# Zero-padded queries in an attention tile, and a reordered first LayerNorm with its stores moved

**Profiler page.** One profiled execution on the slowest core, in us unless ns is written; L12 is line 12 of the kernel. 1 busy time (PEld: TensorE's weight loads), 2 busy tenths in 40 slices (PEclk: granted clock), 3 DMA queues, 4 the chain that ended last, 5 costly groups with the idle time before them and its releaser, 6 DMA issues. The chain is left out here.

```text
span 3106.6 us, 44906 instructions; the slowest of 8 cores (2988.3 to 3106.6 us)
## 1 busy us (share of the span) xinstructions
PE 2613.6 (84%) x14178; PEld 1240.0 (40%) x14258; DVE 1449.4 (47%) x2711; ACT 1216.5 (39%) x1783; POOL 367.5 (12%) x461
## 2 busy tenths in 40 slices
PE   6899897998832677776999999977777699999996
PEld 2433332333210333333555555433333355555542
DVE  1433221221037665656734443366556573444357
ACT  1547665886612355554211111125555431111133
POOL 3000000000000000005300110110000541111022
PEclk9999998998565888888999999998889799999998
DMA  9212113102054100005022220110000405722002
GB/s 145 56 54 70 37 57 59 52 18 55 10 154 158 47 11 6 6 5 82 1 31 31 42 35 10 32 24 11 6 6 5 82 1 77 121 42 35 1 35 103
DMA packets 102312, 140.71 MB, mean 45 GB/s; under 512 B 7822, under 2 KB 80064, under 8 KB 101956
## 3 DMA queue, kind: packets, MB, share of 16 engines
q0 software_dynamic: 53600, 69.25, 13.9%
q1 hardware_dynamic: 48484, 68.53, 7.2%
HBM read 164.85 MB, written 34.40 MB: 64 GB/s over the span
## 5 line engine op out<-in xcount | busy, mean ns | idle before, releaser
L812 ACT ACTIVATE EA_ex<-psAll 128x1024 bf16<-128x1024 f32 (+4 forms) x600 | 450.2, 767 | 215.6 <-PE psAll L728 113.5
L1809 ACT ACTIVATE EF_gl<-psAll,pvc 128x427 bf16<-128x427 f32 (+1 forms) x264 | 163.2, 618 | 930.7 <-PE psAll L1754 930.6
L1894 DVE SCALAR_TENSOR_TENSOR EF_h<-psAll,pvc,EF_gl 128x427 bf16<-128x427 f32 (+1 forms) x264 | 175.0, 663 | 596.6 <-ACT EF_gl L1809 575.5
L1374 ACT ACTIVATE EL_ex<-psAll,bias_l 128x768 bf16<-128x768 f32 (+2 forms) x256 | 213.0, 853 | 150.3 <-PE psAll L1312 149.0
L728 PE MATMUL psAll<-EA_Q,EA_K 64*128 64x512 bf16 (+6 forms) x1200 | 207.4, 341 | 72.7 <-ACT EA_ex L812 65.9
L1880 DVE TENSOR_TENSOR EX<-EX,psAll 128x427 f32<-128x427 f32 x480 | 262.8, 591 | 4.2 <-PE psAll L1732 3.7
L1751 PE MATMUL psAll<-EXB,EWA 128*128 128x427 bf16 x1056 | 215.9, 348 | 35.4 <-POOL EXB L1651 35.4
L1276 PE MATMUL psAll<-EXB,EWA 128*128 128x384 bf16 (+1 forms) x896 | 188.6, 375 | 55.0 <-ACT EL_rs L1363 23.6
L1732 PE MATMUL psAll<-EF_h,EF_WB 128*128 128x427 bf16 (+1 forms) x1056 | 228.9, 346 | 0.5 <-DVE EF_h L1894 0.5
L1754 PE MATMUL psAll<-EXB,EWA 128*128 128x427 bf16 x1056 | 216.0, 348 | 0.0
L1732 PE MATMUL psAll<-EF_h,EWA 128*128 128x427 bf16 x1056 | 214.5, 345 | 0.0
(11 more groups left out here) (156 smaller groups left out, 3404.5 us busy)
## 6 DMA issues: line engine op xcount, KB each, us to landing
EWA<-w POOLq DMA_DIRECT2D x54, 256.0 KB, 8.7
EL_r<-rspill SPq DMA_DIRECT2D x24, 427.0 KB, 5.9
x0spill<-EX SPq DMA_DIRECT2D x6, 1708.0 KB, 11.2
EX<-x0spill POOLq DMA_DIRECT2D x6, 1708.0 KB, 12.5
y<-EX SPq DMA_DIRECT2D x12, 854.0 KB, 4.1
EF_WB<-w POOLq DMA_DIRECT2D x36, 256.0 KB, 15.9
EA_xr<-xk SPq DMA_DIRECT2D x24, 256.0 KB, 3.2
EA_rd<-denspill SPq DMA_DIRECT2D x48, 128.0 KB, 2.9
```

What stands on the lines that cost most here:

```text
L812: a.activation(out=ex[n % NEX][:, :, lo:w], in_=B.ps[:, 2 * (n % 2):2 * (n % 2) + 2, lo:w], func=AF.Exp, scale=0.125).then_inc(exp_d, 1)
L1374: a.activation(out=ex[k % NEX][:, :, 0:w], in_=pset(ev, w), func=AF.Exp, scale=8.0, bias=B.bias[:]).then_inc(exd, 1)
L1809: a.activation(out=gl[n % 2][0:cw, 0:w], in_=B.bank(2 + n % 2)[0:cw, 0:w], func=AF.Gelu, bias=B.pcol(l, PV_B1G, c0 // 128)[0:cw, :]).then_ ...
L1894: v.scalar_tensor_tensor(out=h2[i % 2][0:cw, k, 0:w], in0=B.bank(n % 2)[0:cw, 0:w], scalar=B.pcol(l, PV_B1A, c0 // 128)[0:cw, :], in1=gl[n ...
```

**Old kernel.**

| what | value |
|---|---|
| profiled execution | 3108.38 us; span of the core shown (6) 3106.6 us |
| spans, even cores 0, 2, 4, 6 | 3106.2, 3104.2, 3104.7, 3106.6 us, clock 0.903 to 0.908 |
| spans, odd cores 1, 3, 5, 7 | 2988.3, 2989.3, 2990.9, 2994.4 us, clock 0.925 to 0.926 |
| busy on core 6 | PE 84%, DVE 47%, ACT 39%, POOL 12% |
| last query tile, only scores and values | about 750 to 847 us |
| first LayerNorm, first load to last second cast | 875.7 to 1014.9 us |
| next stage's first instruction, first residual addition | 1019.8 us, 1106.1 us |
| stores of x0 | 6 of 1708 KB, median 11.2 us from issue to landing |
| GpSimd cast of 128x854, float32 to bfloat16 (feed-forward stage) | 903 ns |

**Computes.**

```python
# x: (4, 4096, 1024) float32
Q, K, V = heads(x @ W_q.T), heads(x @ W_k.T), heads(x @ W_v.T)      # 16 heads of 64
attn = softmax(where(causal, Q @ K.T * 64 ** -0.5, -inf))
x0 = layernorm(x + merge(attn @ V) @ W_o.T)
y = x0
for l in range(2):
    h = shift_token(y)                        # half of the channels come from the row before
    q, k, v = heads8(h @ wqkv[l])             # l2norm, scales, rotary
    y = y + local_attention(q, k, v) @ wo[l]  # windows of 512, one look-back window
    h = layernorm(shift_token(y)) * lng[l] + lnb[l]
    a, g = split(h @ w1[l] + b1[l])           # 1024 -> 2 x 2730
    y = y + (a * gelu(g)) @ w2[l] + b2[l]
return layernorm(x0 + y)
```

**Change tried.** In the last query tile of the even cores each query column is laid out twice, once with the lower and once with the upper 64 rows set to zero, and each score matmul then contracts over all 128 rows of K. In the first LayerNorm the loads have a semaphore for each quarter; the squares have two buffers and are made for the next tile after this tile's reciprocal root; VectorE casts the next tile after this tile's subtraction instead of ahead of its statistics; the second cast moves from VectorE to GpSimd, two channel groups in one instruction; the stores of x0 go from SyncE, one after each tile, to ScalarE after its last tile; and the wait for them moves from the end of the stage to the first residual addition of the local attention and to the re-reading of x0 in the last stage.

```diff
+        self.padded = len(self.AT) - 1 if self.AT[-1][3] <= 288 else -1
+        self.QC = max(self.QW, 2 * self.AT[-1][3] if self.padded > 0 else 0)
...
                     for side in range(2):
+                        if t == R.padded:
+                            mm = pe.matmul(B.bank(2 * (n % 2) + side)[:, lo:w],
+                                           K[:, hp, kb * 128:(kb + 1) * 128],
+                                           Q[:, hp, side * w + lo:side * w + w],
+                                           start=True, stop=not diag)
+                            continue
...
+                    elif kind == "Q" and t == R.padded:
+                        v.memset(Q[64:128, un[2], 0:w], 0.0)
+                        v.memset(Q[0:64, un[2], w:2 * w], 0.0)
+                        v.tensor_copy(out=Q[0:64, un[2], 0:w], in_=fbank(n)[0:64, 0:w])
+                        v.tensor_copy(out=Q[64:128, un[2], w:2 * w],
+                                      in_=fbank(n)[64:128, 0:w]).then_inc(f_ev, 1)
...
             def _(g):
...
+                for i in range(NH, NT):
+                    r0, w = TL[i]
+                    for c in range(0, 8, 2):
+                        g.wait_ge(xd, 8 * i + c + 2)
+                        g.tensor_copy(out=B.XB[:, c:c + 2, H0 + r0:H0 + r0 + w],
+                                      in_=B.X[:, c:c + 2, r0:r0 + w]).then_inc(xbc, 1)
...
                 for i, (r0, w) in enumerate(TL):
-                    sp.wait_ge(xd, 8 * (i + 1))
                     if i + 2 < NT:
+                        sp.wait_ge(xd, 8 * (i + 1))
                         load(i + 2)
-                    if i >= NH:
-                        sp.dma_start(out=x03[:, :, r0:r0 + w], in_=B.X[:, :, r0:r0 + w]).then_inc(x_st, 16)
-                sp.wait_ge(x_st, 16 * (NT - NH))
...
             def _(a):
+                def squares(i):
+                    r0, w = TL[i]
+                    if i > 1:
+                        a.wait_ge(st, i - 1)
+                    for c in range(8):
+                        if c % 2 == 0:
+                            a.wait_ge(r_ld[i % 2][c // 2], 16 * (i // 2 + 1))
+                        a.activation(out=sq[i % 2][:, c, 0:w], in_=RB[i % 2][:, c, 0:w],
+                                     func=AF.Square).then_inc(sqd, 1)
...
+                for i in range(NH, NT):
+                    r0, w = TL[i]
+                    a.wait_ge(xd, 8 * (i + 1))
+                    a.dma_start(out=x03[:, :, r0:r0 + w], in_=B.X[:, :, r0:r0 + w]).then_inc(B.x_st, 16)
...
             def _(v):
                 cast_tile(0)
                 for i, (r0, w) in enumerate(TL):
-                    if i + 1 < NT:
-                        cast_tile(i + 1)
...
                         v.tensor_sub(out=RB[i % 2][:, c, 0:w], in0=RB[i % 2][:, c, 0:w],
                                      in1=mc[:, 0:w]).then_inc(chain, 1)
+                    if i + 1 < NT:
+                        cast_tile(i + 1)
                     v.wait_ge(rst, i + 1)
...
-                    if i >= NH:
-                        for c in range(8):
-                            v.wait_ge(xd, 8 * i + c + 1)
-                            v.tensor_copy(out=B.XB[:, c, c0:c0 + w], in_=B.X[:, c, r0:r0 + w])
...
+                        if l == 0 and k == 0:
+                            v.wait_ge(B.x_st, B.x_stores)
                         v.tensor_add(out=X[:, 2 * j:2 * j + 2, X0 + r0:X0 + r0 + w],
...
                 if FINAL:
+                    g.wait_ge(B.x_st, B.x_stores)
```

More of the change, by code:

```diff
@@ L310, in stage_front @@
     B.wv = sb("A_wv", [128, 8, 1024], BF16)
-    B.Q = sb("A_Q", [128, 8, QW], BF16)
+    B.Q = sb("A_Q", [128, 8, R.QC], BF16)
     B.xa = [sb(f"A_x{i}", [128, 8, 512], BF16) for i in range(R.NX)]
@@ L900, in stage_ln0 @@
     NH = sum(r0 < 0 for r0, _ in TL)
-    r_ld = [B.sem(f"ln_r_loaded{i}") for i in range(2)]
+    r_ld = [[B.sem(f"ln_r_loaded{i}_{h}") for h in range(4)] for i in range(2)]
     cast = B.sem("ln_cast")
@@ L910, in stage_ln0 @@
     xd = B.sem("ln_x")
-    x_st = B.sem("ln_x_stored")
+    xbc = B.sem("ln_xb_copied")
+    B.x_st = B.sem("ln_x_stored")
+    B.x_stores = 16 * (NT - NH)
     with ExitStack() as e0:
@@ L914, in stage_ln0 @@
         RB = [sb(f"L_r{i}", [128, 8, TW], F32) for i in range(2)]
-        sq = sb("L_sq", [128, 8, TW], BF16)
+        sq = [sb(f"L_sq{i}", [128, 8, TW], BF16) for i in range(2)]
         mc = sb("L_mc", [128, TW], F32)
@@ L936, in load @@
                                      in_=rs3[:, 2 * h:2 * h + 2, KO + r0:KO + r0 + w]
-                                     ).then_inc(r_ld[i % 2], 16)
+                                     ).then_inc(r_ld[i % 2][h], 16)
                 load(0)
@@ L960, in _ @@
                         pe.wait_ge(sqd, 8 * i + c + 1)
-                        mm = pe.matmul(B.bank(be)[:, 0:w], B.onesD[:], sq[:, c, 0:w],
+                        mm = pe.matmul(B.bank(be)[:, 0:w], B.onesD[:], sq[i % 2][:, c, 0:w],
                                        start=(c == 0), stop=(c == 7))
@@ L966, in _ @@
             def _(a):
-                for i, (r0, w) in enumerate(TL):
-                    if i > 0:
-                        a.wait_ge(st, i)
-                    a.wait_ge(r_ld[i % 2], 64 * (i // 2 + 1))
-                    for c in range(8):
-                        a.activation(out=sq[:, c, 0:w], in_=RB[i % 2][:, c, 0:w],
-                                     func=AF.Square).then_inc(sqd, 1)
+                def squares(i):
[7 more added lines that the diff above has]
+                                     func=AF.Square).then_inc(sqd, 1)
+                squares(0)
+                for i, (r0, w) in enumerate(TL):
                     a.wait_ge(var, i + 1)
@@ L979, in _ @@
                                  scale=-0.5).then_inc(rst, 1)
+                    if i + 1 < NT:
+                        squares(i + 1)
+                for i in range(NH, NT):
+                    r0, w = TL[i]
+                    a.wait_ge(xd, 8 * (i + 1))
+                    a.dma_start(out=x03[:, :, r0:r0 + w], in_=B.X[:, :, r0:r0 + w]).then_inc(B.x_st, 16)
             @block.vector
@@ L987, in cast_tile @@
                     c0 = H0 + r0
-                    v.wait_ge(r_ld[i % 2], 64 * (i // 2 + 1))
                     for c in range(8):
+                        if c % 2 == 0:
+                            v.wait_ge(r_ld[i % 2][c // 2], 16 * (i // 2 + 1))
                         v.tensor_copy(out=B.XB[:, c, c0:c0 + w],
```

**After the run.** Run time went down by 1.1%.

The changed kernel takes 3085.02 us (median), the kernel before 3117.51 us in the same comparison: ratio 0.989, 95% interval 0.987 to 0.9909. That is 32.5 us less, against a forecast of 55. The profiled execution took 3085.11 us. The even cores still set the end: their spans are 3079.6, 3078.7, 3066.5 and 3068.6 us, the odd ones' 2953.6 to 2970.5 us.

A forecast was written before the change was run, and what follows sets the result against it. The even cores were taken to set the end (about 3,106 us against 2,990). Net gains of 22 us in the last attention tile and 33 us in the first norm gave 3117 - 55 = 3062 us, range 3042 to 3088.

The forecast's parts named there:

- The clock in the last tile: Last attention tile: TensorE's clock stays up, ScalarE binds at about 0.65 us; about 100 units gain 28 us.
- weight loads running ahead: Last attention tile: with padded queries all weight loads go ahead of running matmuls; no separate size given.
- The net: Last attention tile: 28 us gained, about 8 us taken back, the earlier third gaining a little; net 22 us.
- Denominators: Last attention tile: their round trip through memory hides behind less work and takes about 8 us back.
- The norm's tile: First norm: statistics and subtraction run under the load; about 14.5 us a tile from 21.5, 35 us gained.
- The end of the norm's stage: End of the first norm: the last store's landing leaves the stage's end, 4 us gained.
- the way to a slower kernel: ScalarE stuck issuing six stores, 6 x 11.2 us, and clock staying at half: 3140 us; chance of slower 0.04.
- the likeliest sum: Whole kernel: net 22 us from last attention tile plus net 33 us from first norm, 55 us, giving 3062 us.
- The next stage's table: Stage after the first norm: six stores compete with its table load, 6 us given back.

The follow-up runs named there:

- the norm's part: The whole change with the padded queries switched off: 3094.93 us, ratio 0.9929 to the kernel before.
- the padding alone: The kernel before with only the padded queries and their score matmuls over 128 rows added: 3095.58 us, ratio 0.9932.

**Why the prediction was right in direction and too high in size.**

The main cause of the measured 32.5 us: the last query tile of the even cores got about 16 us shorter because TensorE's clock, which falls behind waits in both kernels, was soon back at full (on core 6 within about 6 us, where it had stayed at half for 30 and 48 us), the first norm about 33 us shorter because VectorE no longer waits for loads, and the stores of x0, moved to ScalarE at the stage's end, gave 11 us back in the next stage (means of the four even cores; from the start of the last query tile to the first use of the table 332.6 us before, 294.1 after, 38.5 us less; the rest is taken for scatter, below). Alone, the padding made the kernel 17.5 us faster (3095.58 against 3113.09 us) and the norm's part 18.2 us (3094.93).

- **The clock in the last tile: right cause, too large a size.** The forecast was that padded score matmuls keep the clock up and take ScalarE to 0.65 us a unit from 0.96. Measured on core 6, the granted clock in 800 to 825 us rose from 0.50 to 0.93, and a unit at full clock takes 0.57 us. The forecast had the clock stay up throughout, but ScalarE and with it TensorE still stop for a denominator's load (3.21 us at 753 us on core 6), and behind some of those waits three to five units on core 6 run at half clock. It also took 0.96 us from one window for all of some 100 units. From 750 to 825 us, waits included, ScalarE took 0.84 us an instruction before (89 in 75 us) and 0.71 after (106). So ScalarE's idle time in front of the tile's exponentials fell from 41.6 to 25.2 us (means of the four even cores), 16.4 us in place of the 28 forecast. (0.96 less 0.65 us for 100 units would be 31 us; the forecast's 28 is a slip of little weight.) That weight loads running ahead would help shows in almost nothing: at full clock the old kernel also takes 0.57 us, and at half clock the new one takes 0.86 us against 0.90. The net was forecast at 22 us; it is 16.3 us with the whole change and 20.1 us with the padding alone.
- **Denominators: right cause, half the size.** ScalarE's waits for their loads were to take back about 8 us, as less work hides them. Over the eight waits of the tile they grew from 16.4 to 20.9 us (means of the four even cores), 4.5 us, and with the padding alone to 17.9 us. Single cores reached from 12.5 to 19.4 us before and from 19.9 to 22.5 after the change.
- **The norm's tile: right.** Forecast 14.5 us a tile, measured 13.86 (21.46 before): statistics and subtraction run while the load is on its way. That the cast on GpSimd is free was wrong in a part: it took 1832 ns a piece where 903 ns stood in another stage, and VectorE's eight subtractions beside it 5.58 us where they took 4.19. The Trainium skill, "SBUF — State Buffer", section "Who interferes with whom", says that a VectorE instruction with two inputs in SBUF contends with a GpSimd instruction that reads SBUF. The trace agrees as far as the casts and the subtractions go, both longer side by side; the multiplications beside the same casts kept 4.18 us on core 6. With the stores put back behind their tiles it was the other way round in three tiles of core 6, the multiplications at 6.3 us and the subtractions at 4.2.
- **The end of the norm's stage: the step that failed.** The prediction let the last store's landing leave the stage's end and booked 4 us of gain for it, with nothing for the issue of the stores by ScalarE. That issue took 19.23 us for six stores and held the stage's end 7 us beyond GpSimd's last cast. The wait for that issue was named as the way to a slower kernel, at 6 x 11.2 us, but the likeliest sum gave it no time. (That way's own sum, 32 us later and nothing from attention, would end at 3149 us and not at the 3140 given.) With the stores taken out of that stage it was 6.5 us shorter (104.4 against 110.9 us), which is the forecast's 39 us of gain in the stage (143.8 to 104.4).
- **The next stage's table: right cause, half the size.** Six stores competing with it were to cost 6 us; the first table came 15.9 us after the stage's start where it was 5.2, 10.7 us. The Trainium skill, "DMA: Bandwidth & Descriptors", section "Queues, rings and completion order", says that each DMA engine takes turns between the queues that have work, packet by packet. That agrees with a table on SyncE's queue, 5.2 us alone, that needs 15.9 us beside ScalarE's stores.
- **What the stores' new place costs in all** was measured by putting each store back behind its tile on SyncE, with only the wait for them left late: 3059.4 us, ratio 0.9816 to the kernel before. From the norm's first load to the first residual addition this took 195.1 us against 212.3: 17.2 us lost by the late issue. The stores beside the loads lengthened the norm by only 1.6 us, so little of its gain came from keeping them apart. Issuing them later, behind the next stage's first table, got 3072.03 us: the wait moved to the second table, which stood behind them.
- **Not settled:** of the 23 us between forecast and result, 6 are the tile's, 6 the stage's end and 5 the table's; about 5 stand ahead of the last query tile, where almost nothing changed (687.3 to 692.4 us). That section's mean lies between 688.3 and 692.4 us in every changed kernel and its spread over the four cores between 5 and 12 us, against 2.5 in the one execution of the kernel before, so it is taken for scatter between executions; no run isolates it.

**What to carry to other kernels.**

A transfer moved out of a stage to save its wait is only gained if the engine that issues it is free that long and nothing behind it needs the DMA engines soon: here six late stores cost 17 us, and the same stores one by one behind the loads of a stage that VectorE paces cost 1.6. Read the pace at either clock level from the trace before costing a matmul's form, and how much of the stretch runs at either: if the fast level is already at the next engine's limit, all there is to win is the time spent at the slow level.

**What the hardware showed that was not expected.**

- Busy matmuls alone did not bring the clock back. On core 6 it fell behind idle time of TensorE (6.46 and 2.93 us in the kernel before). With score matmuls in pairs over 64 rows, side by side, it then stayed at half for 30 and 48 us, of which TensorE was busy 27.58 and 46.23; with score matmuls over 128 rows, one after the other, it was back at full within about 6 us. Whether the 128 rows do this or the matmuls standing one after the other is not shown: the padding changes both at once.
- Six stores of 1708 KB kept ScalarE in their issue for 19.23 us, and SyncE for 21.40 us where it made them. In the kernel before, one behind each tile, the issue of a store took about 0.5 us.
